# Attention layer on one core: new orders of ScalarE and VectorE in the first stage, weights and last rows on other queues

## What was changed

The rows of x are grouped so that a partition holds rows 128 apart instead of neighbouring ones, and the weights likewise; transposes then read and write contiguous columns. The three weights are issued by ACT's queue instead of SP's. The lists of ACT and DVE in the first stage have another order; PE's list keeps its order. Near the end, POOL issues the stores of tiles 28, 29 and 30 and the loads of x for tiles 30 and 31, which SP issued between its transposes.

```diff
 
     x_tiles = x.rearrange("(t p) d -> t p d", p=P)
     adj_tiles = adj.rearrange("(t p) m -> t p m", p=P)
-    x_groups = x.rearrange("(g p b) d -> g p b d", p=P, b=BPC)
-    x_halves = x.rearrange("(h p b) d -> h p b d", p=P, b=BPC // 2)
+    x_groups = x.rearrange("(g b p) d -> g p b d", p=P, b=BPC)
 
     ctx = ExitStack()
     with ctx:
...
                 sp.dma_start(prob[:, j % ABUFS, q * PAIR:(q + 1) * PAIR],
                              adj[bass.ds(row, P), q * PAIR:(q + 1) * PAIR]).then_inc(adj_loaded[j % ABUFS][q], 16)
 
-            def load_weight(n, w):
-                sp.dma_start(w_in[:, n, :, :], w.rearrange("(p c) n -> p c n", p=P)).then_inc(w_loaded[n], 16)
-
-            sp.dma_start(x_rows[:, 0, 0:HALF], x_halves[0]).then_inc(x_first_loaded, 16)
-            sp.dma_start(x_rows[:, 0, HALF:BPC], x_halves[1]).then_inc(x_loaded[0], 16)
-            load_weight(0, w_v)
+            sp.dma_start(x_rows[:, 0, 0:HALF], x_groups[0][:, 0:HALF]).then_inc(x_first_loaded, 16)
+            sp.dma_start(x_rows[:, 0, HALF:BPC], x_groups[0][:, HALF:BPC]).then_inc(x_loaded[0], 16)
             for g in range(1, GROUPS):
                 sp.dma_start(x_rows[:, g], x_groups[g]).then_inc(x_loaded[g], 16)
-                if g == 1:
-                    load_weight(1, w_q)
-                    load_weight(2, w_k)
                 if g == 5:
                     for q in range(PAIRS):
                         load_adj(0, 0, q)
...
                                    parts[:, q % 2].rearrange("p h m -> p (h m)")).then_inc(turned[q], 16)
             transpose_own(0, 0)
             transpose_own(0, 1)
-            store_tile(LOOPS, 4)
             transpose_own(0, 2)
             transpose_own(0, 3)
-            load_residual(LOOPS, 6)
-            transpose_own(1, 0)
-            store_tile(LOOPS, 5)
-            transpose_own(1, 1)
-            transpose_own(1, 2)
-            load_residual(LOOPS, 7)
-            transpose_own(1, 3)
-            store_tile(LOOPS, 6)
+            for q in range(PAIRS):
+                transpose_own(1, q)
             store_tile(LOOPS, 7)
-            sp.wait_ge(stored, 16 * TILES)
+            sp.wait_ge(stored, 16 * (TILES - 3))
+            sp.wait_ge(stored_late, 16 * 3)
 
         @block.gpsimd
         def _(pool):
...
             for n in range(1, (TILES - FIRST) // 2):
                 combine(n)
 
+            def store_tile(t):
+
+                pool.wait_ge(out_ready, t + 1)
+                nc.gpsimd.dma_start(out[t * P:(t + 1) * P, :], x_out[:, t % 2, :]).then_inc(stored_late, 16)
+
+            def load_residual(t):
+
+                pool.wait_ge(stored_late, 16 * (t - TILES + 3))
+                nc.gpsimd.dma_start(x_out[:, t % 2, :], x_tiles[t]).then_inc(res_late[t % 2], 16)
+
             q = PAIRS - 1
             pool.wait_ge(high_done, PAIRS * (TILES - 2))
             nc.gpsimd.tensor_tensor(parts[:, q % 2, 1, :], prob[:, (TILES - 3) % ABUFS, q * PAIR:(q + 1) * PAIR],
                                     parts[:, q % 2, 0, :], ALU.subtract).then_inc(low_pool, 1)
+
+            store_tile(TILES - 4)
+            load_residual(TILES - 2)
+            store_tile(TILES - 3)
+            load_residual(TILES - 1)
+            store_tile(TILES - 2)
 
         @block.tensor
         def _(pe):
...
                     pe.wait_ge(ht_lo_done, g if g > 2 else 1)
                 for d in range(DC):
                     for b in range(BPC):
-                        last = nc.tensor.transpose(h_keys(g)[:, d, :, b], x_columns[:, g, b, :, d], ident[:])
+                        last = nc.tensor.transpose(h_bank(g)[:, d, b * P:(b + 1) * P],
+                                                   x_rows[:, g, b, d * P:(d + 1) * P], ident[:])
                 last.then_inc(ht_full, 1)
 
             def project_v(g, tiles=range(BPC)):
...
                                ).then_inc(g_hi_done, 1)
 
 
+            for n, w in ((0, w_v), (1, w_q), (2, w_k)):
+                act.dma_start(w_in[:, n, :, :], w.rearrange("(c p) n -> p c n", p=P)).then_inc(w_loaded[n], 16)
             act.wait_ge(eps_ready, 1)
             nc.scalar.activation(table_warm[:, 0:1], ln_eps[:], ACT.Sqrt)
             std_of_half(0)
...
             normalise_half(1)
             h_high_half(0)
             std_of(1)
+            h_high_half(1)
+            normalise(1)
+            act.wait_ge(w_transposed, 1)
+            nc.scalar.copy(wq_t[:].rearrange("p a b -> p (a b)"), ps_o[:, 0, :]).then_inc(wq_t_ready, 1)
             act.wait_ge(w_transposed, 1)
             nc.scalar.copy(wk_t[:].rearrange("p a b -> p (a b)"), ps_o[:, 1, :]).then_inc(wk_t_ready, 1)
-            act.wait_ge(w_transposed, 1)
-            nc.scalar.copy(wq_t[:].rearrange("p a b -> p (a b)"), ps_o[:, 0, :]).then_inc(wq_t_ready, 1)
-            normalise(1)
-            h_high_half(1)
             std_of(2)
+            h_high(1)
             std_of(3)
-            h_high(1)
             normalise(2)
+            v_high(0)
+            std_of(4)
+            h_high(2)
+            normalise(3)
             high_product()
-            v_high(0)
-            normalise(3)
-            h_high(2)
-            std_of(4)
+            v_high(1)
+            h_high(3)
             g_high(0, 0, ps_s[:, 0, BANK:PAIR])
-            v_high(1)
             normalise(4)
-            h_high(3)
             std_of(5)
             v_high(2)
+            h_high(4)
             std_of(6)
-            h_high(4)
             normalise(5)
             v_high(3)
-            h_high(5)
             std_of(7)
             normalise(6)
+            h_high(5)
             normalise(7)
             h_high(6)
             v_high(4)
+            h_high(7)
             nc.scalar.activation(table_warm[:, 1:2], ln_eps[:], ACT.Exp)
-            h_high(7)
+            v_high(5)
             g_high(0, 1, ps_g[:, 1, :])
-            v_high(5)
 
             def bias_of(i, j):
 
...
             identity()
             stats_half(0)
             stats_half(1)
+            rstd_half(0)
+            rstd_half(1)
+            stats(1)
             dve.wait_ge(w_loaded[0], 16)
             largest(0, w_in[:, 0])
-            rstd_half(0)
-            rstd_half(1)
+            rstd_of(1)
+            h_low_half(0)
             weight_scale(0)
-            stats(1)
-            h_low_half(0)
-            rstd_of(1)
+            h_low_half(1)
             stats(2)
             stats(3)
+            rstd_of(2)
+            h_low(1)
+            rstd_of(3)
             dve.wait_ge(m_product, 1)
             largest(1, m_product_out)
-            rstd_of(2)
-            h_low_half(1)
+            stats(4)
+            v_low(0)
+            rstd_of(4)
             weight_scale(1)
-            h_low(1)
-            rstd_of(3)
+            h_low(2)
+            score_scales()
             low_product()
-            v_low(0)
-            stats(4)
-            h_low(2)
+            v_low(1)
+            h_low(3)
             g_low(0, 0, ps_s[:, 0, BANK:PAIR])
-            rstd_of(4)
-            v_low(1)
             stats(5)
-            h_low(3)
             stats(6)
             v_low(2)
             rstd_of(5)
+            rstd_of(6)
             h_low(4)
             stats(7)
-            rstd_of(6)
             v_low(3)
             rstd_of(7)
+            scale_pair(0, 0)
             h_low(5)
-            scale_pair(0, 0)
             scale_pair(0, 1)
             h_low(6)
             v_low(4)
-            score_scales()
             scale_pair(0, 2)
             h_low(7)
             g_low(0, 1, ps_g[:, 1, :])
             scale_pair(0, 3)
             v_low(5)
+            g_low(0, 2, ps_g[:, 0, :])
 
             def result(i, j):
 
...
                     dve.wait_ge(weighed_low, 1)
                 else:
                     dve.wait_ge(weighed, lin(i, UNROLL * PAIRS, PAIRS * (j + 1)))
-                dve.wait_ge(res_loaded[b], lin(i, 16 * UNROLL // 2, 16 * (j // 2 + 1)))
+                if isinstance(i, int) and UNROLL * i + j >= TILES - 2:
+                    dve.wait_ge(res_late[b], 16)
+                else:
+                    dve.wait_ge(res_loaded[b], lin(i, 16 * UNROLL // 2, 16 * (j // 2 + 1)))
                 nc.vector.scalar_tensor_tensor(out=x_out[:, b, :], in0=bank_a[:, 0:D] if last else ps_o[:, b, D:2 * D],
                                                scalar=o_scale[:, b:b + 1], in1=x_out[:, b, :], op0=ALU.mult,
                                                op1=ALU.add).then_inc(o_chain, 1)
```

## The program it belongs to

```python
# x 4096x256, adj 4096x4096, W_Q, W_K, W_V 256x256, all float32
h = jnp.maximum(_layernorm(x), 0.0)
scores = (h @ W_Q) @ (h @ W_K).T
attn = softmax(scores * adj / sqrt(256), axis=1)
return x + attn @ (h @ W_V)
```

## Where the time went without the edit

| | us |
|---|---|
| time, median of 3 runs | 700.71 (700.0 to 701.45) |
| profiled execution, own time | 701.85 |
| its span | 699.9 |
| PE busy | 691.4 (99%) |
| DVE busy | 498.1 (71%) |
| ACT busy | 428.0 (61%) |
| POOL busy | 151.2 (22%) |

### Its profile

One profiled execution on the slowest core, in us unless ns is written; L12 is line 12 of the kernel. 1 busy time (PEld: TensorE's weight loads), 2 busy tenths in 40 slices (PEclk: granted clock), 3 DMA queues, 4 the chain that ended last, 5 costly groups with the idle time before them and its releaser, 6 DMA issues. The chain is left out here.

```text
span 699.9 us, 12242 instructions
## 1 busy us (share of the span) xinstructions
PE 691.4 (99%) x3985; PEld 390.3 (56%) x3985; DVE 498.1 (71%) x1029; ACT 428.0 (61%) x663; POOL 151.2 (22%) x158
## 2 busy tenths in 40 slices
PE   8999999999999999999999999999999999999997
PEld 6775545555555555555555555555555555555556
DVE  7978556676776777677777767777676777777791
ACT  6866514766574667666565675567557665657680
POOL 2999860302002020301102030200303020020000
PEclk9999999999999999999999999999999999999999
DMA  8927966999999999999999999999999999999597
GB/s 329 360 94 146 204 139 136 215 211 222 221 216 237 211 216 227 224 225 212 230 216 223 223 231 214 230 212 226 230 214 230 204 224 227 232 223 168 111 191 150
DMA packets 295640, 147.92 MB, mean 211 GB/s; under 512 B 269504, under 2 KB 277696, under 8 KB 295616
## 3 DMA queue, kind: packets, MB, share of 16 engines
q1 hardware_dynamic: 295616, 147.62, 98.4%
HBM read 76.28 MB, written 4.19 MB: 115 GB/s over the span
## 5 line engine op out<-in xcount | busy, mean ns | idle before, releaser
L638 PE MATMUL ps_o<-v_hl,parts_t 128*128 128x512 f16 x960 | 324.7, 379 | 0.0
L640 PE MATMUL ps_o<-v_hl,parts_t 128*128 128x256 f16 x960 | 261.7, 273 | 0.0
L1283 DVE TENSOR_TENSOR parts<-prob,parts 128x1024 f16<-128x1024 f32 x119 | 152.6, 1282 | 107.0 <-ACT parts L978 106.9
L968 ACT ACTIVATE prob<-prob,exp_bias,exp_scale 128x1024 f32<-128x1024 f32 x128 | 158.7, 1240 | 1.1
L638 PEld LDWEIGHTS ps_o<-v_hl,parts_t 128*128 128x128 f16 x960 | 93.9, 98 | 111.8 <-DMA parts_t<-parts 0.3
L978 ACT CAST parts<-prob 128x1024 f16<-128x1024 f32 x120 | 125.6, 1046 | 30.6 <-DMA parts_t<-parts 28.8
L1234 DVE CUSTOM_DVE_ANT_0 prob<-ps_s,prob,p_max 128x512 f32<-128x512 f32 x154 | 115.1, 747 | 27.2 <-issue 20.2
L1012 ACT COPY ps_s<-ps_s 128x512 f32<-128x512 f32 x56 | 31.9, 570 | 155.5 <-DVE p_max L1234 150.7
L640 PEld LDWEIGHTS ps_o<-v_hl,parts_t 128*128 128x128 f16 x960 | 93.9, 98 | 34.3
L401 POOL TENSOR_TENSOR gf<-gf 128x128 f32<-128x128 f32 x14 | 12.8, 914 | 449.4 <-ACT gf L986 449.4
L579 PE MATMUL ps_s<-ht_hi,ga 128*128 128x512 f16 x168 | 63.7, 379 | 0.6 <-DVE p_max L1221 0.3
(11 more groups left out here) (161 smaller groups left out, 893.4 us busy)
## 6 DMA issues: line engine op xcount, KB each, us to landing
prob<-in_adj_dram SPq DMA_DIRECT2D x128, 512.0 KB, 4.6
x_out<-in_x_dram SPq DMA_DIRECT2D x32, 128.0 KB, 4.2
out_dram<-x_out SPq DMA_DIRECT2D x32, 128.0 KB, 4.4
prob<-in_x_dram SPq DMA_DIRECT2D x7, 512.0 KB, 8.5
parts_t<-parts SPq DMA_TRANSPOSE x120, 5.5
prob<-in_x_dram SPq DMA_DIRECT2D x2, 256.0 KB, 2.8
w_in<-in_L_gnn_W_V_dram SPq DMA_DIRECT2D x1, 256.0 KB, 5.5
w_in<-in_L_gnn_W_Q_dram SPq DMA_DIRECT2D x1, 256.0 KB, 6.5
```

The costliest lines, as they stand in the source:

```text
L638: nc.tensor.matmul(ps_o[:, j % 2, :], parts_t[:, q, 0, col, :], v_hl[:, m, :], start=(m == 0), stop=False)
L640: last = nc.tensor.matmul(ps_o[:, j % 2, 0:D], parts_t[:, q, 1, col, :], v_hl[:, m, 0:D], start=False, stop=(m == TILES - 1))
L968: nc.scalar.activation(v, v, ACT.Exp, bias=exp_bias[:, j % 2:j % 2 + 1], scale=exp_scale[:, 0:1], accum_out=p_sum[:, j % UNROLL, q:q + 1]) ...
L1283: nc.vector.tensor_tensor(parts[:, q % 2, 1, :], prob[:, j % ABUFS, q * PAIR:(q + 1) * PAIR], parts[:, q % 2, 0, :], ALU.subtract).then_in ...
```

## Timing with the edit

The edit cost 3.6% of the run time.

The changed kernel takes 726.47 us (median of 5, 723.13 to 727.47) against 700.71 us (median of 5, 700.0 to 701.98): 1.0358 times as long, 95% interval 1.033 to 1.0386. The direction of the forecast is right, its range of 708 to 721 us is missed.

What follows compares the result with a forecast made beforehand. PE was taken to bound the kernel, busy 99% of the span. The sum was 700.7 + 16.5 (late first score chunk) - 2 (end) = 715.2; predicted 715 us, range 708 to 721.

Steps and rivals of the forecast that it cites:

- The chain through the lists: First stage: reordered ACT and DVE lists start the first score chunk near 42 instead of 25.30 us, 16.5 us late.
- The spread of the largest element of W_V: PE's first spread in the first stage: moves from 7.98 to about 9.8 us, behind DVE's statistics of group 1.
- The three steps listed behind `g_tile`: Between g_tile, near 34, and the first score chunk, near 42: project V 2.8, transposes 1.2, high and low parts 2.2 us.
- Two gaps: PE idles in the first stage about 3.5 us ahead of project_v(0), needing the product's spread, and 5.5 us before g_tile.
- the delay would pass to the end: Behind the first score chunk: nothing gives the 16.5 us back, since PE was saturated there.
- The clock: New PE gaps: if the granted clock falls there, a few us more; not in the sum.
- The end: Kernel's end: SP issues of 1.02 and 0.74 us go to POOL, closer packed transposes may help; 2 us less in all.
- The x loads: Loads of x in 1 KB pieces: could add some time; no size given, not in the sum.

## Looking back

### Why the prediction was right in its direction and wrong in its size

**The main cause, as the runs show it.** The changed lists of ACT and DVE in the first stage make PE wait for steps of the weight product and of the parts. PE is at its limit behind that stage, so nothing is given back. At full clock these waits make the first score chunk 15.8 us late; the granted clock, which falls to half behind them, adds 6.2 us. The kernel before with nothing but the new lists takes 725.84 us against 701.54 us of before on the same chip; the changed kernel with the old lists put back takes 702.36 us. Both runs move the whole of the two lists, with some steps among the first exponentials that the diff ahead leaves out. Of the 24.8 us between the two profiled spans (699.9 and 724.7), 22.0 lie ahead of the first score chunk (25.30 to 47.33 us).

**The chain through the lists: right at full clock, in part by luck.** The prediction followed the new lists step by step, at the durations of the old trace, and put the first chunk at 42 us. With PE's gaps filled by idle matmuls, which feed nothing, so that the clock read 1.00 in the whole first stage, the chunk started at 41.13 us. The steps between missed by more than the end does. The spread of the largest element of W_V was forecast at 9.8 and came at 11.04 us, as the rows of group 1 landed later (their statistics began at 8.42 us) and the filling itself added 0.2; each later stretch was then forecast 0.2 to 0.7 us too long, and the errors partly cancel. The three steps listed behind `g_tile` (2.8, 1.2 and 2.2 us) lead from 34 only to 40.2, not to 42: `g_tile` with four idle matmuls, 1.3 us in the old trace, and the low part of g, 0.4, belong there but are not named. Two gaps were named, about 3.5 us ahead of the second spread (3.45 measured) and 5.5 us ahead of g_tile (5.06). The three others were only implied in the start times: 5.32 us ahead of the first spread, 2.93 ahead of the weight product, 3.04 ahead of the first chunk. That the delay would pass to the end was right too: 22.0 us at the first chunk, 23.9 us at the bias of the last exponentials. Moving the product's steps forward alone gave 717.34 us, moving only the largest element of W_V ahead of the statistics 723.34 us, against 726.47 us for the change as it is. No run takes the rest of the delay apart.

**The clock: the step that failed.** The prediction named a fall of PE's granted clock in the new gaps as "a few us more" and left it out of its sum, at 0. It was worth 6.2 us ahead of the first chunk (47.33 against 41.13 us with the gaps filled). That alone is more than the 5.8 us by which the range reached above the sum. Behind the chunk the delay grew by another 1.9 us; there project_v(2) ran from 48.69 to 53.07, most of it at half clock, 4.4 us instead of 2.8, which makes up 1.6 of it. The prediction itself foresaw idle stretches of 3.5 and 5.5 us. What it had no row for was the price of the work behind them: the trace of before reads 1.00 in all of its first 60 us, and only the changed kernel shows that the matmuls of project_v start 0.21 us apart at the lower clock, instead of 0.11. The whole time fell by less than these 8.1 us when the gaps were filled, to 721.35 us, 5.1 less than the changed kernel. At the bias of the last exponentials that run was 7.9 us ahead of the changed kernel, but its end took 39.3 us instead of 35.5; why stays open. The Trainium skill, page "TensorE: Matmul & The Clock Gate", section "What's actually happening", says that "the default state is throttled, and activity releases the throttle". The traces agree: the clock read 1.00 while PE was kept busy with idle matmuls, and 0.50 from 25 to 30 us behind gaps of 2.93 and 3.45 us.

**The end: wrong in sign.** The prediction took off 2 us, mainly because a store and a load of 1.02 and 0.74 us that SP issued in the chain went to POOL. Their rows did leave the chain, but the kernel before with that move alone took 702.76 us, 1.2 us more than before (ratio 1.0015, 1.0005 to 1.0026). A row of SP in the chain was read as time that SP needs. The rows show that much of it was waiting: the last four transposes took 8.6 us of SP's time when that store and load stood between them (10.6 us with these two), and 12.57 us, about 3.1 each, with nothing between them. The likely reason, not shown by a run of its own, is that the 16 DMA engines were busy throughout, with 200 GB/s over 25 us before and 202 GB/s with POOL's transfers, at a busy share of about 1.1 in both. In the changed kernel PE started on the last two quarters of the final tile at 716.52 and 719.15 us, before at 691.25 and 694.35; less the 23.9 us of delay that is 1.4 and 0.9 us later. Why the third quarter lands later when POOL's transfers run beside the transposes was not tried. The Trainium skill, page "DMA: Bandwidth & Descriptors", section "Issuing engines are not separate DMA queues", says that DMAs of any issuing engine run on the same 16 engines, and that issuing from several saves only the sequencer's time, "usually small relative to the DMA itself". The kernel with that move alone agrees: it gained nothing by it (702.76 against 701.54 us).

**The x loads: small.** The prediction allowed for a cost of the 1 KB pieces. The statistics of group 1 started at 8.42 us with new layout and queues and at 7.64 us without them, under the same lists, and the first chunk at 47.33 and 45.96 us. So they cost at most about 1.4 us in the profiled runs under the new lists, in which the clock also fell in different places; the medians of the two kernels, 726.47 and 725.84 us, lie within the spread of either. Under the old lists they cost nothing at the first chunk: 24.65 us with them, 24.70 and 25.30 us in two traces without.

The sum in spans: waits at full clock 15.8 (later x included), clock ahead of the chunk 6.2, behind it 1.9, end 0.9, together 24.8 us. Forecast were 16.5 less 2, so 14.5. The miss of 10.3 us (11.3 between the forecast 715.2 and the median 726.47) is 6.2 + 1.9 of the clock and what followed the chunk, and 2.9 of the end, less 0.7 by which the waits were overrated.

### What to carry to other kernels

Where every engine works off its own list, walk the new lists against each other with the durations of the old trace: here the delay at the first saturated stretch of the bottleneck came out within 1 us (16.7 against 15.8), with errors along the way that partly cancelled. Then look at every gap of PE that this walk finds, and price what stands behind it at half clock; here that was 6.2 us on top of 15.8. A long issue in SP's queue need not be work of SP: where the DMA engines are busy throughout, as here, moving other transfers away from that queue gained nothing.

### What the runs showed of the hardware that was not expected

The same gap did not always cost the clock. Ahead of the weight product PE idled 2.93 us in the changed kernel, and the product then took 1.97 us, as before (1.99). With the new lists alone the gap was 2.92 us, and the product took 3.44 us, although the clock had read 1.00 from 16 to 19 us, while PE went idle:

```profile
19.69 3.44 PE L482 MATMUL ps_s<-wk_t,wq_t 128*128 128x256 f32 x8 [2.92 <-ACT wk_t L923]
```

In the changed kernel's five executions the time follows the mean granted clock roughly: 723.13 us at 0.993, 726.15 to 727.47 us at 0.983 to 0.988. The kernels with such gaps in PE's work also seem less steady: their executions lie within 4.0 to 6.1 us (four kernels, four or five executions each), those of the one with filled gaps within 2.2 us (four), and those of the kernel before within 2.0, 3.5 and 1.6 us (5, 19 and 7 of them). With so few executions that is a hint and no more.

Moving the store and the load between the last four transposes out of SP's queue did not shorten SP's time there. The four transposes alone took 12.57 us, against 8.6 us before, and 10.6 us before with the store and the load.
